# A wavelet convolution on one core: level 1's two PSUM banks are split by columns instead of by rows

**Trace summary.** The page is one execution under the profiler, slowest core; times in us unless marked ns, Lnnn a source line. Parts: engine busy times, 40 slices in busy tenths (PEclk is TensorE's granted clock), DMA queues, the critical chain, the costliest instruction groups (busy, mean ns, idle before and its releaser), DMA issues.

```text
span 2004.8 us, 93435 instructions
## 1 busy us (share of the span) xinstructions
PE 1819.1 (91%) x41696; PEld 1656.3 (83%) x41696; DVE 1492.1 (74%) x3294; ACT 978.1 (49%) x1682; POOL 963.7 (48%) x964
## 2 busy tenths in 40 slices
PE   0589999999999999999999999999999999999996
PEld 0478888888888888888888888888888888888886
DVE  7388777878777878777777777787877787878763
ACT  3245545454545454545454545454554545454542
POOL 0045454554545454545454546454545454545545
PEclk9999999999999999999999999999999999999998
DMA  8856666666666666666666666666666666666643
GB/s 236 203 153 181 190 185 182 188 180 200 171 179 189 195 176 191 182 196 175 194 176 193 175 193 180 191 183 184 188 191 176 189 187 185 188 184 195 183 112 102
DMA packets 148223, 365.97 MB, mean 183 GB/s; under 512 B 24657, under 2 KB 61521, under 8 KB 147537
## 3 DMA queue, kind: packets, MB, share of 16 engines
q1 hardware_dynamic: 147824, 360.00, 63.5%
HBM read 194.56 MB, written 165.35 MB: 180 GB/s over the span
## 4 chain that ended last, share of the span: by engine, by line
issue 52%; POOL 48%; POOLq 0%
POOL X L283 38%; POOL N L270 10%; POOLq L153 0%; POOLq L49 0%; POOLq L270 0%; POOLq L850 0%
## 5 line engine op out<-in xcount | busy, mean ns | idle before, releaser
L624 PE MATMUL O<-TW,XH 64*128 64x96 f16 (+3 forms) x16128 | 1072.3, 217 | 30.4 <-DMA TW<-table 20.2
L624 PEld LDWEIGHTS O<-TW,XH 64*128 64x128 f16 (+1 forms) x16128 | 782.1, 95 | 111.8 <-issue 71.9
L624 PE MATMUL O<-TW,XL 64*128 64x96 f16 (+3 forms) x8064 | 826.6, 216 | 3.9 <-issue 3.9
L283 POOL TENSOR_TENSOR X<-X,N 112x448 f32<-112x448 f32 x768 | 768.9, 1040 | 7.5
L270 POOL TENSOR_TENSOR N<-N 112x448 f32<-112x448 f32 x192 | 194.6, 1034 | 1028.9 <-ACT N L352 1028.9
L520 DVE SCALAR_TENSOR_TENSOR X<-O,X 112x448 f32<-112x448 f32 (+2 forms) x960 | 510.1, 574 | 60.2 <-PE O L624 56.5
L624 PEld LDWEIGHTS O<-TW,XL 64*128 64x128 f16 (+1 forms) x8064 | 517.6, 96 | 5.8 <-issue 5.6
L313 ACT ACTIVATE XH<-S 128x448 f16<-128x448 f32 x672 | 334.7, 542 | 374.7 <-PE S L617 298.9
L497 DVE TENSOR_TENSOR XL<-S,XH 128x448 f16<-128x448 f32 x672 | 395.0, 620 | 86.5 <-ACT XH L313 77.4
L456 DVE BATCH_NORM_STATS2 ST<-X 112x6 f32<-112x448 f32 x768 | 438.3, 616 | 2.7 <-DMA X<-in_x 2.6
L617 PE MATMUL S<-ident,XN 112*128 112x112 f32 x2688 | 338.0, 264 | 82.4 <-DVE XL L504 60.6
(11 more groups left out here) (56 smaller groups left out, 452.7 us busy)
## 6 DMA issues: line engine op xcount, KB each, us to landing
X<-in_x SPq DMA_DIRECT2D x384, 392.0 KB
out<-X SPq DMA_DIRECT2D x384, 392.0 KB
TW<-table SPq DMA_DIRECT2D x384, 72.0 KB, 2.4
TW<-table SPq DMA_DIRECT2D x384, 30.0 KB, 3.2
table<-X SPq DMA_DIRECT2D x2, 3360.0 KB, 25.1
table<-EA SPq DMA_DIRECT2D x1, 2400.0 KB, 34.4
table<-X SPq DMA_DIRECT2D x2, 672.0 KB, 12.1
table<-EA SPq DMA_DIRECT2D x1, 480.0 KB, 24.0
```

What stands on the lines that cost most here:

```text
L283: op = nc.gpsimd.tensor_tensor(v[:, :, a, :, :], v[:, :, a, :, :], n, ALU.add)
L624: op = nc.tensor.matmul(bank, lhs, rhs, start=not begun[0], stop=True, skip_group_check=True)
```

**Timings so far.**

- time, median of 3: 2003.52 us (1992.81 to 2005.14)
- the profiled execution: 2006.58 us, span 2004.8 us
- granted TensorE clock, mean: 0.996 of full speed
- PE busy: 1819.1 us (91%), 41,696 matmuls
- PEld busy (weight loads): 1656.3 us (83%)
- DVE (VectorE) busy: 1492.1 us (74%)
- ACT (ScalarE) busy: 978.1 us (49%)
- POOL (GpSimd) busy: 963.7 us (48%)

**Task.**

```python
def _L0_conv_ref(x, base_w, base_b, base_scale, wconv_w, wscale):
    cur = x
    for i in range(3):                        # three levels
        co = haar2d(cur)                      # four bands of half the size
        cur = co[:, :, 0]
        flat = dwconv(co.reshape(B, C * 4, h, w), wconv_w[i]) * wscale[i]   # 5x5, depthwise
        level_coeffs.append(flat.reshape(B, C, 4, h, w))
    next_ll = 0
    for i in reversed(range(3)):
        co = level_coeffs[i].at[:, :, 0].add(next_ll)
        next_ll = ihaar2d(co)
    base = dwconv(x, base_w) * base_scale + base_b
    return base + next_ll

out = x + _L0_conv_ref(_gn(x), ...)
```

**Change tried.** Level 1's 8 rows by 112 columns stood in the banks A as four rows by 112 columns each. Now each bank holds all eight rows of 56 columns. An own part whose columns lie in one bank is one product of 8 x 24 = 192 columns instead of two of 96; only the group in the middle (g = 3) touches both banks. The outer parts need both banks at once for their pairs, so they run in two portions: first the upper half's parts for bank 0 beside the lower half's for bank 1, then the other way round. The first portion stays where `outer_1` was; the second comes after `inner(ch, 0)` and waits for the first. ScalarE waits for both halves of the second portion and writes N1 in two column halves.

```diff
             def n1_out(ch):
-                wait(act, l1_done, at(1, ch, 1))
+                wait(act, l1_done, at(2, ch, 2))
                 wait(act, xadd_done, at(PARTS, ch))
+                dst = N1[0:P, :].rearrange("p (r w) -> p r w", r=8)
                 for b in range(2):
-                    op = nc.scalar.activation(N1[0:P, b * 4 * HC:(b + 1) * 4 * HC], A[b][0:P, 0:4 * HC], ACT.Copy,
+                    op = nc.scalar.activation(dst[:, :, HB * b:HB * b + HB], bank_view(A[b], 8, HB)[0:P], ACT.Copy,
                                               scale=0.5 / (S_X * S_W))
                 op.then_inc(n1_evac, 1)
...
+            def columns_1(g, b):
+                a0, a1 = max(16 * g - 4, HB * b), min(16 * g + 20, HB * b + HB)
+                return a0 - HB * b, a1 - HB * b, a0 - (16 * g - 4), a1 - (16 * g - 4)
+
             def own_1(ch, groups, begun):
                 for g in groups:
-                    a0, a1 = max(16 * g - 4, 0), min(16 * g + 20, HC)
-                    w0, w1 = a0 - (16 * g - 4), a1 - (16 * g - 4)
                     for part, wp in PRODUCTS:
+                        lhs = (XL1 if part else XH1)[:, g, SHIFT:SHIFT + 128]
                         for b in range(2):
-                            lhs = (XL1 if part else XH1)[:, g, SHIFT:SHIFT + 128]
-                            op = add(bank_view(A[b], 4, HC)[:, :, a0:a1], lhs,
-                                     weights(TW1, ch, ALL, 4 + 4 * b, 8 + 4 * b, wp, w0, w1), begun[b])
+                            a0, a1, w0, w1 = columns_1(g, b)
+                            if a0 < a1:
+                                op = add(bank_view(A[b], 8, HB)[:, :, a0:a1], lhs,
+                                         weights(TW1, ch, ALL, 4, 12, wp, w0, w1), begun[b])
                 return op
 
-            def outer_1(ch):
-                for g in range(NG):
-                    a0, a1 = max(16 * g - 4, 0), min(16 * g + 20, HC)
-                    w0, w1 = a0 - (16 * g - 4), a1 - (16 * g - 4)
+            def outer_1(ch, b):
+
+                for g in range(4):
+                    g_top, g_bottom = (g, 3 + g) if b == 0 else (3 + g, g)
+                    a0, a1, w0, w1 = columns_1(g_top, b)
+                    c0, c1, x0, x1 = columns_1(g_bottom, 1 - b)
                     for part, wp in PRODUCTS:
                         t = XL1 if part else XH1
-                        add(bank_view(A[1], 4, HC)[:, :, a0:a1], t[TOP, g, 2 * SHIFT:2 * SHIFT + 128],
-                            weights(TW1, ch, TOP, 0, 4, wp, w0, w1), [True])
-                        op = add(bank_view(A[0], 4, HC)[:, :, a0:a1], t[BOTTOM, g, 0:128],
-                                 weights(TW1, ch, BOTTOM, 12, 16, wp, w0, w1), [True])
-                op.then_inc(l1_done, 1)
+                        top = add(bank_view(A[b], 8, HB)[:, 4:8, a0:a1], t[TOP, g_top, 2 * SHIFT:2 * SHIFT + 128],
+                                  weights(TW1, ch, TOP, 0, 4, wp, w0, w1), [True])
+                        bottom = add(bank_view(A[1 - b], 8, HB)[:, 0:4, c0:c1], t[BOTTOM, g_bottom, 0:128],
+                                     weights(TW1, ch, BOTTOM, 12, 16, wp, x0, x1), [True])
+                return top, bottom
+
+            def outer_1_first(ch):
+                top, bottom = outer_1(ch, 0)
+                top.then_inc(top1_done, 1)
+                bottom.then_inc(bottom1_done, 1)
+
+            def outer_1_second(ch):
+
+                wait(pe, top1_done, at(1, ch, 1))
+                wait(pe, bottom1_done, at(1, ch, 1))
+                for op in outer_1(ch, 1):
+                    op.then_inc(l1_done, 1)
...
                 outer(ch, 0, begun[0])
                 if ch > 0:
-                    outer_1(ch - 1)
+                    outer_1_first(ch - 1)
                 inner(ch, 0, begun[0])
+                if ch > 0:
+                    outer_1_second(ch - 1)
                 haar_1(ch)
                 own(ch, 0, begun[0]).then_inc(o_done, 1)
```

More of the change, by code:

```diff
@@ L33, in build @@
     QC = W // 4
+    HB = HC // 2
     EPS = 1e-5
@@ L128, in build @@
         bottom_done = sem("bottom_done")
+        top1_done = sem("top1_done")
+        bottom1_done = sem("bottom1_done")
         o_done = sem("o_done")
@@ L209, in load_tw @@
                     half_tile(TW2, 2, half, 0)
-                wait(sp, l1_done, at(1, ch, -1))
+                wait(sp, l1_done, at(2, ch, -2))
                 for half in range(2):
@@ L813, in _ @@
                 period(ch)
-            outer_1(C - 1)
+            outer_1_first(C - 1)
+            outer_1_second(C - 1)
 def kernel(x, L0_conv_base_w, L0_conv_base_b, L0_conv_base_scale, L0_conv_wconv_w, L0_conv_wscale):
```

**Predicted.** TensorE, 91% busy, was taken to wait each period on a slackless loop through ScalarE and VectorE. Loss 0.45 minus gain 0.08 us, over about 90 periods, gave 33 us; forecast 2034 us, range 2011 to 2046 us.

**Outcome.** The kernel now needs 1.2% more time.

The changed kernel took 2027.21 us (median, 2024.1 to 2033.88) beside 1998.16 us (1990.88 to 2005.14) for the kernel before. The ratio is 1.0118, 95% interval [1.0081, 1.0155]: slower by about 24 us by this ratio (the two medians lie 29 us apart). The profiled execution has a span of 2022.3 us, against 2004.8 us before.

What follows compares the result with a forecast made beforehand.

Steps and rivals of the forecast that it cites:

- My sum: Net loss per period, 0.45 - 0.08 = 0.37 us, over the 90 or so of 96 periods that wait: 33 us.
- two that I had at 0.08 us each: Per period, 0.08 us gained by 192-column own products and about 0.08 us lost to 24 outer pairs instead of 21.
- No slack in the chain: ScalarE idled 2.33 us before level 1's outer parts ended, so any delay of that end delays the transposes.
- The loss: Level 1 ends 0.45 us later per period: some 0.38 us for inner and a small gap, about 0.08 us for added pairs.
- The gain of 0.08 us per period: Level 1's own parts: one 192-column product costs nearly what two of 96 cost, saving 8 us in all.
- the way to the other side: Own parts save some 0.3 us, issuing stalls already cover part of the wait: about 1998 us; within 1%: 0.2, faster: 0.06.
- this cover: Irregular stalls in issuing already cover part of TensorE's wait before the transposes; no separate size given.

**Why the prediction was right.**

**The main cause.** The kernel is slower because level 1 ends later in each period, behind nine pairs of level 0 (`inner`) that used to come after it. TensorE's transposes wait on a chain that starts at that end: ScalarE copies the banks out, normalises, copies out level 1's transposed input, VectorE subtracts. The chain kept its 3.34 to 3.35 us, its start moved back by 0.39 us against `haar_1`, and TensorE's wait at its end grew from 60.6 to 106.5 us. With the two portions moved ahead by one place and all else of the change kept, the wait was 64.7 us and the kernel took 1991.43 us, 0.5% less than the kernel before. With the old layout and old products, and only the last three groups of outer parts put behind `inner`, the wait was 102.3 us and the kernel took 2045.46 us, 2.1% more than before. So the place of the end is both needed and enough.

**Forecast and measurement.** I forecast 2034 us, 30.5 us above the 2003.5 us then known, range 2011 to 2046 us. (My sum, 33 us, would have given 2036.5 us.) Measured were 2027.21 us and a ratio of 1.0118, 24 us. The direction, the range and the main cause were right. The smaller terms were not: two that I had at 0.08 us each were too large and cancelled, which was luck, and one that I left out was larger than both.

**No slack in the chain: right.** ScalarE had waited 2.33 us for level 1's end in the traced period before, and waited 1.90 us in one after. It was free at both times, so its copy could not catch up. An engine 49% busy was on the path all the same, because of the fixed order of its work. Copying A out in two column halves cost ScalarE nothing, as forecast: the median copy took 541 ns before and 540 ns after.

**The loss: right in its main term, and mis-sized in the other.** I summed 0.45 us per period: some 0.37 us for `inner`, which the end of level 1 now comes behind, and 0.08 us for the three added pairs. `inner` took 0.37 us (1010.34 to 1010.71 in the trace of the changed kernel). The added pairs cost about 0.03 us: two portions of 0.44 us each, against 0.85 us for the 21 pairs before (1002.41 to 1003.26 in its trace). I also put both terms into the wait. The pairs don't belong there, as they delay `haar_1` and the work behind it as much as the end of level 1. The median wait grew by 0.39 us, which is the move of the copy against `haar_1` and no more. Taken by itself, the late end costs some 34 us of the whole time: that is the distance between the changed kernel (1.0118 of the kernel before) and the one with the portions moved ahead (0.9949). My 0.37 us over 90 periods, 33 us, was right for this step.

**The gain of 0.08 us per period: four times too large.** The own parts of groups 4 to 6 took 0.80 us instead of 0.82 us. In groups 0 to 2 the products gained another 0.02 us (group 3 began 0.70 us after group 0 instead of 0.72 us), but the transposes behind them began 1.16 us after group 0's first product in both kernels. So about 0.02 us per period, 2 us in all, reached the time, where I gave 8 us. What holds those transposes is not shown. Six products of 192 columns fill 0.49 us, and twelve of 96 fill 0.51 us: 82 ns for one of the former, 42 ns for one of the latter. In a stretch without stalls, the way from the first own product of group 4 to `haar_1` is 2.50 us in the changed kernel and 2.51 us with the old products, so gain and added pairs cancel at 0.02 to 0.03 us each. Fewer, larger products gave only what lies above the streaming of columns, and the added pairs took it back. The Trainium skill, page "TensorE: Matmul & The Clock Gate", section "Back-to-back issue gap", gives an isolated gap of N/2.4 + 2.5 ns at the full clock; an estimate by it is 42.5 ns for 96 columns and 82.5 ns for 192, and this trace agrees. The same section says that in streams with weight loads 128 columns take about 81 ns; the 42 ns here for 96 columns, each with its weight load, don't agree with that as a floor, and the measurement decides.

**What was left out of the sum: stalls in issuing.** I named them only as the way to the other side. They did fall, from 31 us in the profiled execution before to 8.7 us after, more than the 8 us that I counted as the gain. In these two executions that is the largest item set against the 46 us by which the wait grew, and they differ by only 17.5 us. In the other profiles, one execution each, the stalls were 17 us with the portions moved ahead, 22 us in the changed kernel with ScalarE normalising before it copies A out, 30 us with the old products and the late end, and 27 us in the old kernel with ScalarE normalising first. So all three kernels with the new products have less of them than all three with the old ones. This fits the 10 us by which the kernel with the portions moved ahead beats the kernel before, since its products and pairs save nothing. It is also the likely reason why the forecast was 7 us too high. That it is the count of instructions (93,435 before, 91,227 after) that does it was not tried alone.

**Why the wait grew by more than the move.** The mean wait grew by 0.48 us per period in the changed kernel, for a move of 0.39 us, and by 0.43 us in the old kernel with the late end, for a move of 0.36 us. In the kernel before, a stall in issuing between level 1's end and `haar_1` covered part of the wait, since ScalarE's chain ran meanwhile. Its trace has 13 such periods, with 4.3 us less wait than at the median, 0.05 us per period. With the late end nothing lies between the two, and every stall ahead of `haar_1` delays the chain too. That accounts for about half of the rest of 0.07 to 0.09 us; the other half stays open. I had named this cover in the prediction as a way to lose less; the late end took it away.

**What the wait is worth when it is taken away.** Taking 1.24 us out of the chain, by letting ScalarE normalise before it copies A out, made the changed kernel 26 us faster than it was (2001.42 against 2027.21 us). It made the kernel before no faster (2006.53 us), where I had expected 45 to 60 us. In one period of three the normalising, put first, waits for the group's statistics, and the wait comes back at twice its size; in the others, as I read the waits, the next limits stand close behind: TensorE waits 19.0 us for the group's mean, and VectorE 42.2 us for the loads of x. Why those loads come later there stays open. So 60.6 us of wait was not 60.6 us to be won, while each piece added to it was paid almost in full.

**What to carry to other kernels.**

Before moving work that an engine waits for, find the chain behind its last signal and ask what now stands ahead of that signal; a move of 0.37 us was paid in nearly every one of 96 periods here, while the total of the work stayed the same. Merging products whose weight loads are already hidden saves only the few ns above the streaming of their columns (here 0.02 us per period for 18 products fewer). In this kernel a wait in the profile told what a further delay costs better than what its removal brings, since the next limit may stand right behind it. Stalls that fall inside a chain's running time hide in its wait; stalls ahead of the chain's start don't.

**What the runs showed of the hardware.**

Pairs of 64-row products in different halves of the array ran together: three pairs of 96 columns took 0.13 us, 42 ns a pair, as long as one 128-row product of 96 columns. A pair of 80 beside 48 columns took no longer than a pair with 80 on both sides (36 ns): six such pairs and six of 96 columns took 0.44 us, and by the wider sides alone they would have taken 0.47 us. Two signals and two waits between the portions left no gap in the traced period, with nine pairs (0.37 us) in between.
